# Attention and channel mixing on one core: small units reordered over two spare banks, and the shift rows sent by ScalarE instead of SyncE

## What was changed

SPARE is ordered anew, so that other units follow one another on a bank (the Q and K units on one, the MT units on the other); the mixing layer's R and KV move to a later iteration (offset -3), for which x1 has two buffers and the program one more iteration. The gate units leave the start and run in batch 0's group 0, at slots 1, 4, 7 and 10, on spare bank 0; Q0 at t = 0 waits for them. At the start ScalarE sends K0 of group 0 and SP all the rest, and DVE makes the middle parts of Q0 and K0. The shift rows of every group are sent by ScalarE, right after its copy.

```diff
 SPARE = {
-    "V1": (0, 1, -1), "MT0": (0, 4, -1), "HT": (0, 7, 1), "V0": (0, 11, 0),
-    "Q0": (1, 1, 1), "H2T": (1, 3, -2), "MT1": (1, 4, 0), "K0": (1, 7, 1), "KT": (1, 11, -2),
-    "R": (2, 1, -2), "Q1": (2, 3, 1), "MT2": (2, 4, 0), "KV": (2, 7, -2), "OB0": (2, 11, -1),
-    "K1": (3, 1, 1), "OB1": (3, 3, -1), "MT3": (3, 4, 0), "WO": (3, 7, -1),
+    "V1": (0, 1, -1), "R": (0, 3, -3), "MT0": (0, 4, -1), "HT": (0, 6, 1), "KV": (0, 8, -3),
+    "V0": (1, 1, 0), "Q0": (1, 3, 1), "MT1": (1, 4, 0), "K0": (1, 7, 1), "H2T": (1, 11, -2),
+    "Q1": (2, 1, 1), "MT2": (2, 4, 0), "K1": (2, 7, 1), "KT": (2, 11, -2),
+    "OB0": (3, 1, -1), "MT3": (3, 4, 0), "OB1": (3, 6, -1), "WO": (3, 8, -1),
 }
+GATES_AT = ((0, 1), (0, 4), (0, 7), (0, 10))
-READ_LAG = {'Q0': 2, 'K0': 2, 'Q1': 2, 'K1': 2, 'KV': 1, 'WO': 5}
-WO_SECOND = 4
-NORM_X = (3, (5, 7, 8))
+READ_LAG = {'WO': 4}
+WO_SECOND = 3
+NORM_X = (3, (3, 4, 5))
-MIX_END = (8, 11)
+MIX_END = (7, 10)
...
-    FIRST, LAST = -1, B + 1
+    FIRST, LAST = -1, B + 2
-        x1 = sb("x1", [P, TT, C])
+        x1 = [sb(f"x1_{i}", [P, TT, C]) for i in range(2)]
...
-        START_BANK = {"K0": sq_bank[0], "K1": st_bank[0]}
-        gate_bank = (sq_bank[1], sq_bank[2], po_bank, st_bank[1])
+        START_BANK = {"K0": sq_bank[0], "Q1": po_bank, "K1": st_bank[0]}
...
-            def load_shifts(t, tv, g):
-                db, pg = group_at(g, 1)
-                if not works(t + db):
-                    return
-                sp.wait_ge(read[f"MT{g}"], tv + db + 1)
-                sp.dma_start(q_stack[STACK:SHIFTED, pg, :, :].rearrange("i h (q n) -> i (h q) n", n=P),
-                             shift_T[:, pg % 2, :]
-                             ).then_inc(shift_loaded[pg], 16)
...
                     if t == 0 and g == 0 and slot == 0:
-                    pe.wait_ge(s_gates, len(gate_bank))
                     pe.wait_ge(read["K1"], 1)
                     pe.wait_ge(s_first_stack[0], 16 * 2 * len(Q_PARTS))
...
+                if t == 0 and u == "Q0":
+                    pe.wait_ge(s_gates, len(GATES_AT))
...
-                        if t == FIRST and (g, slot) == SPARE["K1"][:2]:
-                            gate_units()
+                        if t == 0 and (g, slot) in GATES_AT:
+                            gate_unit(GATES_AT.index((g, slot)))
...
             def first_parts():
-                for half in range(2):
-                    for u in (f"Q{half}", f"K{half}"):
-                        spare_read(u, FIRST, FIRST)
-                    for u in (f"Q{half}", f"K{half}"):
-                        i = 0 if u[0] == "Q" else 1
-                        act.wait_ge(read[u], 1)
-                        nc.scalar.copy(parts[:, i, half, 1, :], rest[:, i, :]).then_inc(mid_done[u], 1)
-                act.wait_ge(lo_done["K0"], 1)
-                for s in range(len(K_PARTS)):
-                    act.dma_start(k_stack[s * HD:(s + 1) * HD, 1, :, :],
-                                  parts[HD * GH:2 * HD * GH, 1, 0, K_PARTS[s], :]).then_inc(s_first_stack[1], 16)
-                gate_reads()
+                spare_read("Q0", FIRST, FIRST)
+                spare_read("K0", FIRST, FIRST)
+                for part, done in enumerate((hi_done, mid_done, lo_done)):
+                    act.wait_ge(done["K0"], 1)
+                    for s in range(len(K_PARTS)):
+                        if K_PARTS[s] == part:
+                            act.dma_start(k_stack[s * HD:(s + 1) * HD, 0, :, :],
+                                          parts[0:HD * GH, 1, 0, part, :]).then_inc(s_first_stack[0], 16)
+                    if part == 1:
+                        spare_read("Q1", FIRST, FIRST)
+                spare_read("K1", FIRST, FIRST)
...
                     nc.scalar.copy(shift_T[:, pg % 2, :], ps[0:PARTS * GQ, 0:P // 2].bitcast(BF16)
                                    ).then_inc(read[u], 1)
+                    act.wait_ge(read[u], b1)
+                    act.dma_start(q_stack[STACK:SHIFTED, pg, :, :].rearrange("i h (q n) -> i (h q) n", n=P),
+                                  shift_T[:, pg % 2, :]).then_inc(shift_loaded[pg], 16)
```

More of the change, by code:

```diff
@@ L350, in body @@
                         save_half(t, tv, 0)
-                    load_shifts(t, tv, g)
                     if g == 2 and t == FIRST:
-                        first_stack(0, ("Q0", "K0"))
-                        first_stack(1, ("Q0",))
+                        first_stack(0, ("Q0",))
+                        first_stack(1, ("Q0", "K0"))
                     if g == 3 and works(t + 1):
@@ L372, in body @@
                                      ).then_inc(x_loaded, 16)
-                    if g == 3 and works(t - 2):
-                        sp.wait_ge(y_done, tv - 1)
+                    if g == 1 and works(t - 3):
+                        sp.wait_ge(y_done, tv - 2)
                         apart(sp)
-                        sp.dma_start(out[tv - 2].rearrange("(t p) c -> p t c", p=P), y[:, :, :]
+                        sp.dma_start(out[tv - 3].rearrange("(t p) c -> p t c", p=P), y[:, :, :]
                                      ).then_inc(stored, 16)
@@ L393, in _, with gate_unit @@
             pe.wait_ge(s_const, 1)
[L395 to L402, removed]
+            def gate_unit(n):
+                if n == 0:
+                    pe.wait_ge(s_gate_T, 1)
+                else:
+                    pe.wait_ge(s_gates, n)
+                for i in range(4):
+                    last = nc.tensor.matmul(spare[0][:, i * C:(i + 1) * C], lhsT=gate_wide[:, 4 * n + i, :],
+                                            rhs=ident_f[:, :], start=True, stop=True)
+                last.then_inc(s_gate_units, 1)
             def p2_unit(t, tv, g, slot):
@@ L579, in exp_unit, with gate_read @@
                                      scale=SCALE).then_inc(exp_done, 1)
[L581 to L585, removed]
-            def first_parts():
-                for half in range(2):
-                    for u in (f"Q{half}", f"K{half}"):
-                        spare_read(u, FIRST, FIRST)
-                    for u in (f"Q{half}", f"K{half}"):
-                        i = 0 if u[0] == "Q" else 1
-                        act.wait_ge(read[u], 1)
-                        nc.scalar.copy(parts[:, i, half, 1, :], rest[:, i, :]).then_inc(mid_done[u], 1)
-                act.wait_ge(lo_done["K0"], 1)
-                for s in range(len(K_PARTS)):
-                    act.dma_start(k_stack[s * HD:(s + 1) * HD, 1, :, :],
-                                  parts[HD * GH:2 * HD * GH, 1, 0, K_PARTS[s], :]).then_inc(s_first_stack[1], 16)
-                gate_reads()
+            def gate_read(n):
+                act.wait_ge(s_gate_units, n + 1)
+                nc.scalar.copy(gates[:, 2 * n:2 * n + 2, :, :].rearrange("p b i c -> p (b i c)"), spare[0][:, :]
+                               ).then_inc(s_gates, 1)
+            def first_parts():
+                spare_read("Q0", FIRST, FIRST)
[9 more added lines that the diff above has]
+                spare_read("K1", FIRST, FIRST)
             def copy_out(t, tv, g):
@@ L649, in spare_read @@
                     act.wait_ge(ready[u], b1)
-                    if works(t - 3):
-                        act.wait_ge(read["KV"], tv - 2)
+                    if works(t - 4):
+                        act.wait_ge(read["KV"], tv - 3)
                     nc.scalar.activation(tanh_r[:, :], ps[:, :], ACT.Tanh, scale=0.5).then_inc(read[u], 1)
@@ L681, in body @@
                                 first_parts()
+                            if t == 0 and (g, slot - 1) in GATES_AT:
+                                gate_read(GATES_AT.index((g, slot - 1)))
             iterations(act, body)
@@ L809, in spare_read @@
                                             ).then_inc(read[u], 1)
+                    if t == FIRST and half == 0:
+                        dve.wait_ge(read[u], 1)
+                        nc.vector.tensor_copy(parts[:, i, half, 1, :], rest[:, i, :]).then_inc(mid_done[u], 1)
                 elif u == "WO":
@@ L812, in spare_read @@
                     dve.wait_ge(xres_loaded, 16 * b1)
-                    if works(t - 2):
-                        dve.wait_ge(y_done, tv - 1)
-                    nc.vector.tensor_tensor(x1[:, :, :], ps[:, :].rearrange("p (t c) -> p t c", t=TT),
+                    if works(t - 3):
+                        dve.wait_ge(y_done, tv - 2)
+                    nc.vector.tensor_tensor(x1[(t - 1) % 2][:, :, :], ps[:, :].rearrange("p (t c) -> p t c", t=TT),
                                             x_res[:, :, :], ALU.add).then_inc(read[u], 1)
@@ L819, in spare_read @@
                     dve.wait_ge(read["R"], b1)
-                    if works(t - 3):
-                        dve.wait_ge(y_done, tv - 2)
+                    if works(t - 4):
+                        dve.wait_ge(y_done, tv - 3)
                     nc.vector.scalar_tensor_tensor(out=rkv[:, :, :],
@@ L845, in body @@
```

(44 more changed lines are left out.)

## The computation

```python
mod = (_silu(c) @ wmod).reshape(8, 6, 1, 128)
sa, ca, ga, sb, cb, gb = (mod[:, i] for i in range(6))
ga = (2 * (ga >= 0) - 1) * maximum(abs(ga), 0.25)      # gb the same
h = layernorm(x) * (1 + ca) + sa
q, k, v = heads(h @ Wq), heads(h @ Wk), heads(h @ Wv)   # 16 heads of 16
p = softmax(where(causal, q @ k.T / sqrt(8), -inf))
x = x + ga * ((p @ v).reshape(8, 512, 256) @ Wo)
h = layernorm(x) * (1 + cb) + sb
h_prev = h shifted by one token
xr = mu_r * h + (1 - mu_r) * h_prev                     # xk with mu_k
r = sigmoid(xr @ W_r.T); k = square(relu(xk @ W_k.T))
return x + gb * (r * (k @ W_v.T))
```

## The kernel as it stood

| quantity | before |
|---|---|
| median of 3 runs | 442.28 us |
| profiled execution, its own time | 443.45 us |
| its span in the trace | 441.7 us |
| PE matmul busy | 372.4 us (84%) |
| PE weight load busy | 212.0 us (48%) |
| DVE busy | 327.5 us (74%) |
| ScalarE (ACT) busy | 260.9 us (59%) |
| GpSimd (POOL) busy | 237.6 us (54%) |

### Its profile

The page is one execution under the profiler, slowest core; times in us unless marked ns, Lnnn a source line. Parts: engine busy times, 40 slices in busy tenths (PEclk is TensorE's granted clock), DMA queues, the critical chain, the costliest instruction groups (busy, mean ns, idle before and its releaser), DMA issues. The chain is left out here.

```text
span 441.7 us, 9141 instructions
## 1 busy us (share of the span) xinstructions
PE 372.4 (84%) x2844; PEld 212.0 (48%) x2844; DVE 327.5 (74%) x1304; ACT 260.9 (59%) x554; POOL 237.6 (54%) x413
## 2 busy tenths in 40 slices
PE   3866689896989899899989898989898999988735
PEld 3432235343654465365645555546555654553423
DVE  4568777694888788888889897988888798852132
ACT  2422557574676657766766667766766677667301
POOL 6523245453667557665757477665675365345410
PEclk9969889898999999999999999999999999999956
DMA  4294454252534363255426363536343632000000
GB/s 145 86 203 162 154 184 129 95 189 100 196 101 158 121 225 117 92 197 198 143 95 208 124 210 107 178 108 213 127 138 117 217 122 95 19 27 25 25 0 24
DMA packets 47304, 57.16 MB, mean 129 GB/s; under 512 B 4248, under 2 KB 41112, under 8 KB 47256
## 3 DMA queue, kind: packets, MB, share of 16 engines
q1 hardware_dynamic: 46776, 56.18, 39.2%
q10 hardware_dynamic: 480, 0.39, 0.6%
HBM read 28.91 MB, written 25.69 MB: 124 GB/s over the span
## 5 line engine op out<-in xcount | busy, mean ns | idle before, releaser
L759 DVE CUSTOM_DVE_ANT_0 sq<-sq,causal 128x512 f32<-128x512 f32 (+3 forms) x512 | 241.1, 512 | 68.9 <-PE sq L439 67.6
L578 ACT ACTIVATE probs<-st 128x384 f32<-128x384 f32 (+1 forms) x384 | 195.2, 531 | 124.8 <-PE st L416 123.1
L416 PE MATMUL st<-q_stack,k_stack 99*128 99x512 bf16 (+3 forms) x512 | 134.8, 305 | 18.1 <-DMA q_stack<-shift_T 9.6
L439 PE MATMUL sq<-k_stack,q_stack 96*128 96x512 bf16 (+3 forms) x512 | 135.5, 309 | 6.3 <-ACT gates L584 5.1
L925 POOL TENSOR_SCALAR_AFFINE_SELECT probs<-probs 128x512 f32<-128x512 f32 x128 | 80.7, 655 | 44.7 <-PEq L545 44.7
L416 PEld LDWEIGHTS st<-q_stack,k_stack 99*128 99x128 bf16 x512 | 47.3, 98 | 78.8 <-ACT probs L578 28.6
L454 PE MATMUL po<-probs,v_ones 128*32 128x512 f32 (+3 forms) x1024 | 82.7, 441 | 0.0
L759 DVE DVE_READ_ACCUMULATOR2_ANT shift<- 128x1 f32 x512 | 71.8, 140 | 0.0
L439 PEld LDWEIGHTS sq<-k_stack,q_stack 96*128 96x128 bf16 x512 | 45.5, 99 | 24.5 <-DVE shift L759 8.2
L454 PEld LDWEIGHTS po<-probs,v_ones 128*32 128x32 f32 x1024 | 26.8, 109 | 49.6 <-issue 46.7
L967 POOL CAST parts<-rest 128x512 bf16<-128x512 f32 x28 | 17.1, 609 | 47.9 <-DVE rest L808 47.9
(11 more groups left out here) (92 smaller groups left out, 382.4 us busy)
## 6 DMA issues: line engine op xcount, KB each, us to landing
stacks_dram<-parts SPq DMA_DIRECT2D x30, 384.0 KB, 3.1
q_stack<-stacks_dram SPq DMA_DIRECT2D x30, 384.0 KB
k_stack<-stacks_dram SPq DMA_DIRECT2D x30, 384.0 KB
stacks_dram<-parts SPq DMA_DIRECT2D x30, 256.0 KB, 3.8
stacks_dram<-parts SPq DMA_DIRECT2D x30, 128.0 KB, 4.3
x_in<-in_x_dram SPq DMA_DIRECT2D x8, 256.0 KB, 2.8
x_res<-in_x_dram SPq DMA_DIRECT2D x8, 256.0 KB, 4.6
out_dram<-y SPq DMA_DIRECT2D x8, 256.0 KB, 2.9
```

The lines of the kernel that those rows point to most:

```text
L416: last = nc.tensor.matmul(ps[:, at:at + N - kb * P], lhsT=k_stack[0:SHIFTED, pg, h, kb * P:(kb + 1) * P], rhs=q_stack[0:SHIFTED, pg, h, kb ...
L439: last = nc.tensor.matmul(ps[:, at:end], lhsT=q_stack[0:STACK, g, h, qb * P:(qb + 1) * P], rhs=k_stack[0:STACK, g, h, 0:(qb + 1) * P], sta ...
L578: nc.scalar.activation(probs[:, pg % 2, h, lo:hi], st_bank[slot % ST][:, 0:hi - lo], ACT.Exp, scale=SCALE).then_inc(exp_done, 1)
L759: last = nc.vector.tensor_tensor_reduce(out=row, in0=row, in1=causal[:, N - (qb + 1) * P:N], scale=1.0, scalar=LOWEST, op0=ALU.add, op1=AL ...
```

## Measured

Faster: a run takes 4.8% less time than it did.

The kernel after took 421.65 us (median of 4 runs, 420.87 to 422.14) against 443.02 us for the kernel before on the same chip (441.69 to 444.01): a ratio of 0.9518 (95% interval 0.9484 to 0.9551), 21.4 us less. The profiled execution took 421.90 us, its span is 420.1 us. Of the 21.6 us by which the span is shorter, PE's matmuls account for 5.3 us (busy 367.1 us against 372.4 us, at a mean granted clock of 0.974 against 0.953); the other 16.3 us is time in which PE stood still. In the control among the experiments one execution of four was disturbed (903.57 us); it is left out, and so is the profile taken in it.

A forecast was written before the change was run, and what follows sets the result against it. No engine was taken as full for a whole batch; PE's standing still in its fixed order was the removable time. Half of 12.6 + 11.7 us of waits plus 3 us at the start: about 15 us off 442.28, so 427 us, range 414 to 440.

The forecast's parts named there:

- The unit MT, which transposes the maxima, would no longer wait for DVE: At transposition MT, PE waited 11.7 us in 14 waits for DVE to free the Q or K bank; different banks remove this.
- The wait for the shift rows, 12.6 us, would shrink by half: Before probability units, PE's load side stood 12.6 us in 8 waits; ScalarE sending rows avoids SP's 4.44 us of saves.
- Only half of the waits would turn into time: Of 12.6 + 11.7 us of PE waits, half was expected to become time, as other waits take their place.
- The start would gain 3 us net: At the start, without gates ahead, the first score unit moves from 25.14 to near 21 us; part comes back, net 3 us.
- ScalarE's issues, 32 of about 0.75 us, would mostly be hidden: On ScalarE, 32 issues of 0.78 us, about 25 us, fall beside slot 5's value matmuls, where it has slack; mostly hidden.
- The way to a slower kernel: Each ScalarE issue delays the next exponential and PE: 25 us added against some 15 saved, 452 us; chance of slower 0.13.
- The extra iteration would not lengthen the end: At the end, the added iteration holds no attention work and leaves the last chain of dependent units as long as before.

The follow-up runs named there:

- the control: The kernel after with only DVE's read of Q1 one slot later, banks as in the change: ratio 0.9569, times 421.21, 421.26 and 424.40 us.

## Review

### Why the prediction was right, and where its sum was off

The forecast was 427 us, with a range of 414 to 440 us; 421.65 us was measured, 21.4 us less than before where 15 us was forecast. **The main cause: PE issues everything in one fixed order, and the new order lets it stand less at small units whose bank or input another engine has not finished, while sending the shift rows from ScalarE keeps the earlier shift units from running into the next wait.** In one batch in the middle PE's waits fell from 4.00 us to 1.61 us and the batch from 46.79 us to 44.39 us, with the same work in it. With the rows sent by SP again the new kernel took 431.39 us; with only its MT2 unit moved behind Q1 on one bank, and Q1 read one slot later, 434.11 us.

- *The unit MT, which transposes the maxima, would no longer wait for DVE, 11.7 us of waits.* Right: the wait is no longer in the list. Such a wait is also worth its price: in the new kernel one MT unit put on the bank of Q1 cost 12 to 13 us (434.11 us) against the same kernel with only the later read of Q1 (421.21 to 424.40 us). The trace puts it at a wait of 1.50 us and 0.94 us of time a batch, and, in two batches of six, a lower clock behind it (mean 0.86 granted in a group of 12.07 us that takes 10.43 us at 1.00).
- *The wait for the shift rows, 12.6 us, would shrink by half.* Wrong as it was put. In the new kernel it is 11.5 us on PE's load side, and 6.7 us against 9.6 us on the matmul side; the first such wait even grew, from 1.51 to 4.13 us. In the old order the route had little to take in a batch: with the route alone changed the old kernel gained 3.4 us by the medians and 5.9 us between the two profiled executions, where 5.5 us came in the one batch after 82 us and about 0.5 us in each later one, less 2.3 us at the start. The gain of the route lies in waits that the new order would have made. With SP as sender the new kernel shows 13.6 us of them on the matmul side, and takes 9.7 us longer.
- *Only half of the waits would turn into time.* This is the term that was mis-sized. In one batch in the middle the time fell by as much as the waits did, 2.40 us for 2.39 us. Over the whole span, on PE's matmul side, MT's wait went whole (11.7 us) and the shift rows gave 2.9 us: 14.6 us where 12.15 us was counted. Two waits were not in the sum at all: R, a product of the mixing layer that waits for its mixing step, 0.85 us a batch, and OB, the transposition of the attention output, which waits for it, 0.76 us. Both are gone after R and KV moved to a later place and OB0 and OB1 to other slots, 10.5 us in all; new waits for exponentials (4.8 us) and in WO, the output projection (4.9 us), take nearly as much back. That the sum came within 6.4 us of the measured gain is in part luck, since these two omissions nearly cancel.
- *The clock* was not in the sum either. PE's matmuls are busy 5.3 us less after, 3.26 us of it in the one batch after 82 us. Before, PE stood 1.50 us in MT just ahead of that batch and 3.27 us in it for shift rows issued behind the saves, and behind these waits the mean granted clock was 0.58 from 82 to 85 us and 0.50 from 103 to 106 us; the batch took 50.07 us, and takes 43.25 us after, at 1.00. The Trainium skill (TensorE: Matmul & The Clock Gate, What's actually happening) says that the clock gate follows how busy PE has lately been; by that, the trace agrees, with a clock of 0.50 behind the wait of 3.27 us and 1.00 ahead of it.
- *The start would gain 3 us net, with the first score unit near 21 us.* Right in size by the first copy of shift rows, 2.96 us, but not by the way that was given. The first score unit starts at 23.47 us instead of 25.14 us, 1.67 us earlier, and MT's first wait of 1.74 us, which is part of the 11.7 us, is gone as well. The gates were not all that held that unit: with only the route of the shift rows changed, the old kernel started it at 25.16 us, and the trace puts that wait down to the key transfers, the last gate copy having ended at 24.71 us. In the new kernel it waits for the key transfers too.
- *ScalarE's issues, 32 of about 0.75 us, would mostly be hidden.* Right. PE's matmul side waits 11.1 us for exponentials instead of 6.3 us, but 10.3 us of that is there in the new kernel with SP as sender too, so about 1 us goes with the 23 us that the issues take (32 times 723 ns). The way to a slower kernel, each issue delaying PE, does not show.
- *The extra iteration would not lengthen the end.* Right: from the last MT1 copy to the end it is 75.5 us against 77.0 us before.

What stays open: how much of the remaining 11.3 us, that is the change without its route, comes from MT's bank and how much from R, KV and OB was not run apart. Putting only MT1 and MT3 of the old order on another bank, with H2T and OB1 in their place behind Q0 and K1, made the old kernel slower (447.62 us): the two units then waited for the same reads, and PE's matmuls took 1.0 us more of each batch, for a reason that is not known. That a bank which is read late should have behind it a unit that comes late fits these runs, but no other full order was tried.

### What to carry to other kernels

List, for one steady stretch, the lines of the bound engine that carry a wait, and sum them for both kernels, new waits included: where that engine's order is fixed and its busy time stays, the difference was the gain here (2.39 us of waits, 2.40 us of time). Look at the busy time too: with MT1, MT3 and the route alone changed in the old kernel, it grew by 1.0 us a batch, more than the 0.5 us that the waits gave. A wait that moves has to be followed to the unit that takes its place: the order of two units and the route, tried in the old kernel, gave ratios of 1.0116 and 0.9922 alone and 1.0018 together, while the full order with R, KV, OB and the start gave 0.9518. A small transfer that gates the bound engine belongs on a queue that has nothing long to issue ahead of it; see then what the old queue issues earlier, for here the first shift rows came later by it.

### What the hardware showed that I had not expected

The 12 KB transfer of the shift rows takes about as long on either queue in the middle of the run, while the stacks are loaded and saved: 6.1 us from its issue on SP to the matmul that waits for it, and 5.9 us on ScalarE's own queue to the weight load. What the second queue saves there is the 1.4 us by which the issue comes earlier. The Trainium skill (DMA: Bandwidth & Descriptors, Issuing engines are not separate DMA queues) says so: starting transfers from several engines saves only the sequencer's time to start them. The trace agrees there, with 6.1 against 5.9 us.

At the start the sender mattered in another way. In the new kernel the first shift rows took 7.70 us from ScalarE and 4.73 us from SP, in the old one 7.96 and 4.32 us. With ScalarE as sender SP had issued two loads of the stacks just before them; with SP as sender these loads came behind. The old kernel with MT1 and MT3 moved shows less of it, 6.5 against 6.1 us.

The clock can fall behind a short stop: a wait of 1.50 us in MT2's place was followed by a mean granted clock of 0.86 over the next 12.07 us in one batch, and by 1.00 after the same wait in the next, so the cost of such a wait differs from batch to batch. What decides between them is not shown.
